# Cross-attention and mixture-of-experts block on eight cores: gate weights copied down the rows by transfers, four slots for the key and query parts, maxima copied by two engines

## The chip, the cores and the metric

One Trainium2 chip, all eight of its cores, one launch. The batch of 64 sequences is split eight ways, so each core computes 8 sequences on its own and no core waits for another. The metric is the device time in microseconds of the slowest core.

## What is computed

`x` is (64, 128, 128): 64 sequences of 128 tokens with 128 features. `ctx_1024` is (64, 77, 128). All data are fp32.

```python
x = x + attention(layernorm(x), ctx)          # 16 heads of 8 features, 77 keys, softmax over the keys
x = x + ffn(layernorm(x))

def ffn(xf):                                  # T x 128
    g = sigmoid(xf @ gate_w.T)                # T x 16 experts
    topv, topi = top_k(g, 4)
    combine = scatter(topv / sum(topv), topi) # T x 16, twelve zeros in each row
    h = silu(xf @ e_win) * (xf @ e_vin) * combine.T[:, :, None]   # 16 experts of 64 hidden features
    return (silu(xf @ ws_in) * (xf @ vs_in)) @ ws_out + h @ e_wout
```

## The kernel before

Nothing is scheduled automatically: for each engine a text (`PE_ORDER`, `ACT_ORDER`, `DVE_ORDER`, `SP_ORDER`, `POOL_ORDER`) lists stage names with an index, and the engine runs exactly that list. Semaphores join the lists.

**Attention** goes by sequence `n` = 0 to 7. `turn` transposes the context and the normalised tokens, `project` makes keys and queries, and `high` (ScalarE) and `low_qk` (VectorE) split them into a rounded part and a remainder in `qk_part`, which has two slots (`n % 2`). SyncE's `spread_high` and `spread_low` move the parts with three transfers per sequence into `kq`, head features on 32 rows each (`to_rows`). For sequence 0 `spread_k` and `spread_q` do it with three transfers each. GpSimd's `keys` builds the masked keys `kz`. `score` makes one quarter of the scores per index, `part_max` (VectorE) takes its maxima, `turn_max` transposes them, and `maxima` (ScalarE) copies four pieces of 4 rows into the query tile. `shifted` computes the scores once more, keys on the rows and the maximum subtracted, `expo` (ScalarE) takes the exponential, `attend` multiplies with the values `vz`, and `turn_heads`, `normalise`, `turn_normal`, `project_out`, `residual1` finish the sequence. The bias of the output projection (`load_o`, then `bias_rows` and `output_bias`) has to be ready before `attend:0`, and in TensorE's list `output_bias:0` stands ahead of `shifted:0`. `warm` is a matmul without use that keeps TensorE occupied.

**The feed-forward part** works on two groups `g` of four sequences (512 tokens). A piece `q` (0 to 17) is one tile of 128 hidden rows of one group: eight tiles hold two experts each, the ninth (pieces 0 and 17) is the shared expert. `hidden(q)` is 6 matmuls of 128x512 (three each for two products), then come `silu` (ScalarE, for the first four pieces `tanh` and VectorE's `gated`), `times_value` (VectorE), `weigh` (VectorE, only on the 16 pieces with experts), `round_hidden` (ScalarE), `low` (GpSimd, but VectorE for piece 17) and `down(q)`, 3 more matmuls of 128x512 that add up in `acc_ps`. Two pairs of PSUM banks take the products of `hidden` in turn.

**The gate.** VectorE makes the weights `comb` with the tokens on the rows. `turn_comb` transposes them, so that the 16 experts lie on rows. `weigh` needs each expert's row of 512 weights on the 64 rows of that expert's hidden features. The kernel before gets this from TensorE: `comb_turned` (ScalarE) rounds the turned weights, `comb_low` (VectorE) adds the remainder on rows 64 to 79, and `weights(q)` multiplies with `pick`, a matrix of zeros and ones that VectorE's `round_pick` builds at the start, one matmul of 128x512 per piece, into `comb_ps` or `exp_ps`. `weigh` reads its factor from that bank.

SyncE's list ends with the loads of the feed-forward weights (`load_w`); after it only the three stores of the output follow.

Of the kernel before, what the change touches and what calls it, by code (L numbers as in the profile page):

```python
# [37 lines left out]
QUART = 4  # L38
# [27 lines left out]
LOW_AT, COMB = 64, 64 + EXPERTS  # L66
# [23 lines left out]
warm:0 warm:0 warm:0 warm:0 first_turn_k:0 warm:0 first_project_k:0 warm:0 turn:0 warm:0 project:0 turn:1 warm:0  # L90
warm:0 warm:0 warm:0 project:1 project_v:0 warm:0 warm:0 warm:0 warm:0 warm:0 warm:0 project_v:1 warm:0 turn:2
warm:0 warm:0 project:2 score:0 score:1 warm:0 warm:0 score:2 warm:0 project_v:2 score:3 warm:0 turn:3 turn_max:0
warm:0 project:3 output_bias:0 warm:0 warm:0 shifted:0 shifted:1 score:4 project_v:3 score:5 shifted:2 score:6
turn:4 score:7 warm:0 project:4 turn_max:1 attend:0 score:8 score:9 project_v:4 shifted:3 turn_heads:0 shifted:4
turn:5 score:10 turn_normal:0 score:11 shifted:5 project_out:0 project:5 turn_max:2 attend:1 project_v:5 score:12
score:13 turn_heads:1 shifted:6 shifted:7 turn_normal:1 score:14 score:15 shifted:8 project_out:1 turn:6 warm:0
turn_max:3 attend:2 project:6 score:16 turn_heads:2 shifted:9 shifted:10 score:17 turn_normal:2 shifted:11
project_v:6 score:18 project_out:2 score:19 attend:3 turn:7 turn_max:4 score:20 score:21 project:7 turn_heads:3
score:22 shifted:12 turn_normal:3 shifted:13 score:23 shifted:14 project_out:3 score:24 turn_max:5 attend:4 score:25
turn_ffn:0 turn_ffn:1 shifted:15 score:26 turn_ffn:2 turn_ffn:3 shifted:16 shifted:17 turn_heads:4 score:27 gate:0  # L100
turn_max:6 turn_normal:4 attend:5 score:28 shifted:18 project_out:4 turn_heads:5 score:29 shifted:19 turn_normal:5
project_v:7 score:30 project_out:5 shifted:20 score:31 hidden:0 turn_max:7 attend:6 hidden:1 shifted:21 turn_ffn:4
turn_heads:6 turn_comb:0 shifted:22 hidden:2 shifted:23 turn_normal:6 down:0 weights:1 attend:7 weights:2 hidden:3
turn_heads:7 turn_ffn:5 project_out:6 down:1 weights:3 turn_normal:7 hidden:4 project_out:7 down:2 hidden:5 hidden:6
weights:4 weights:5 turn_ffn:6 turn_ffn:7 hidden:7 gate:1 weights:6 hidden:8 hidden:9 weights:7 down:3 down:4
weights:8 hidden:10 hidden:11 hidden:12 turn_comb:1 down:5 down:6 hidden:13 weights:9 weights:10 down:7 down:8
weights:11 weights:12 hidden:14 hidden:15 weights:13 weights:14 down:9 down:10 down:11 down:12 weights:15 weights:16
hidden:16 hidden:17 turn_sum:0 down:13 down:14 down:15 down:16 down:17 turn_sum:1 turn_sum:2
"""
ACT_ORDER = """  # L110
first_turned_k:0 norm1:0 first_high_k:0 turned:0 norm1:1 high:0 turned:1 high:1 values:0 norm1:2 turned:2 norm1:3
high:2 values:1 norm1:4 values:2 norm1:5 turned:3 maxima:0 high:3 norm1:6 expo:0 values:3 expo:1 turned:4 expo:2
high:4 maxima:1 heads_out:0 values:4 norm1:7 expo:3 turned:5 heads_turned:0 expo:4 expo:5 high:5 maxima:2
heads_out:1 split_high:0 expo:6 values:5 heads_turned:1 expo:7 expo:8 turned:6 maxima:3 heads_out:2 high:6 norm2:0
expo:9 expo:10 heads_turned:2 expo:11 values:6 split_high:1 heads_out:3 turned:7 maxima:4 high:7 expo:12
heads_turned:3 expo:13 expo:14 norm2:1 maxima:5 norm2:2 heads_out:4 norm2:3 expo:15 ffn_in:0 expo:16 expo:17
gate_exp:0 maxima:6 heads_turned:4 heads_out:5 expo:18 heads_turned:5 expo:19 split_high:2 expo:20 tanh:0 maxima:7
norm2:4 round_hidden:0 tanh:1 heads_out:6 expo:21 values:7 comb_turned:0 expo:22 tanh:2 expo:23 round_hidden:1
heads_out:7 norm2:5 tanh:3 heads_turned:6 round_hidden:2 heads_turned:7 silu:4 silu:5 norm2:6 silu:6 norm2:7
# [12 lines left out]
part_max:16 part_max:17 part_max:18 residual1:2 stats2:2 tail_values:6 part_max:19 part_max:20 part_max:21
one_over:3 normalise:3 part_max:22 low_qk:7 mean2:2 part_max:23 residual1:3 stats2:3 mean2:3 part_max:24 part_max:25
split_low:1 part_max:26 one_over:4 part_max:27 normalise:4 gate_den:0 gate_value:0 gate_top:0 part_max:28
residual1:4 one_over:5 normalise:5 part_max:29 gate_best:0 part_max:30 residual1:5 stats2:4 part_max:31 gate_rest:0
mean2:4 gate_keep:0 gated:0 times_value:0 tail_values:7 split_low:2 gate_comb:0 gated:1 times_value:1 one_over:6
comb_low:0 stats2:5 normalise:6 mean2:5 gated:2 times_value:2 weigh:1 weigh:2 gated:3 one_over:7 residual1:6
normalise:7 times_value:3 weigh:3 stats2:6 residual1:7 mean2:6 stats2:7 mean2:7 times_value:4 times_value:5
times_value:6 weigh:4 weigh:5 weigh:6 times_value:7 gate_den:1 gate_value:1 gate_top:1 times_value:8 times_value:9
gate_best:1 weigh:7 weigh:8 times_value:10 gate_rest:1 gate_keep:1 gate_comb:1 times_value:11 comb_low:1  # L140
times_value:12 weigh:9 weigh:10 times_value:13 weigh:11 weigh:12 weigh:13 times_value:14 times_value:15 weigh:14
weigh:15 times_value:16 weigh:16 times_value:17 residual2:0 low:17 residual2:1 residual2:2
# [15 lines left out]
def build(nc, x_d, ctx_d, ident_d, qkv_d, out_w_d, win_d, vin_d, wout_d, out_d):  # L158
    with ExitStack() as ctx:
# [15 lines left out]
        def front_of(n):  # L175

            return comb_ps if n == 1 else front
# [13 lines left out]
        def unit_bank(j):  # L191
            return (score_ps, hin_ps, vin_ps)[j]
# [26 lines left out]
        def second(q):  # L219

            return q >= SECOND and q % 2 == 1

        def last_in_bank(q):

            return max((p for p in range(q) if second(p) == second(q)), default=None)

        def hin_bank(q):
            return front if second(q) else hin_ps

        def vin_bank(q):  # L230
            return back if second(q) else vin_ps

        def comb_bank(q):
            return exp_ps if second(q) else comb_ps

        def mxT_ps(n):

            return hin_ps[:, 0:TOK] if early(n) else score_ps[:, KW:KW + TOK]
# [581 lines left out]
        def _(pe):  # L820
# [78 lines left out]
            def shifted(i):  # L899
# [4 lines left out]
                if c == 0:  # L904
                    pe.wait_ge(mxT_ok, n + 1)
# [215 lines left out]
```

## Time and profile before

| | before |
|---|---|
| time, median of 2 runs | 113.09 us (112.73 to 113.45) |
| profiled execution, its own time | 113.97 us |
| span of its slowest core (core 7) | 112.2 us; all cores 109.3 to 112.2 |
| TensorE busy | 104.0 us (93%) |
| VectorE busy | 76.4 us (68%) |
| ScalarE busy | 76.2 us (68%) |
| GpSimd busy | 65.4 us (58%) |
| transfers | 7.06 MB; the SyncE queue's packets took 26.1% of 16 engines' span |

The span runs from a core's first to its last instruction; the time is 1.8 us longer than it. The profile is of core 7. Busy time of TensorE is overlapped: matmuls of 128x512 last about 395 ns each and start about 234 ns apart when nothing holds them up. In the 40 slices of the page TensorE stands at 9 tenths or more from slice 8 to slice 37 without a break, the transfer engines are nearly idle from slice 19 to slice 37, and the granted clock of TensorE reads 5 in two slices (8 and 9) and 9 in the others.

### The profile page before, as it was taken

How to read it: one execution, taken by the hardware profiler on the slowest of the kernel's cores; microseconds unless marked ns; L12 is line 12 of the kernel's file. 1: busy time of each engine (PE TensorE's matmuls, PEld its weight loads, DVE VectorE, ACT ScalarE, POOL GpSimd, SP SyncE). 2: the span in 40 equal slices, each digit the busy share in tenths (PEclk: the TensorE clock that was granted, in tenths of full speed). 3: DMA queues.
4: the chain of work that ended last, by engine and by line, in shares of the span. 5: the costliest groups of instructions: out<-in, count | busy, mean ns of one | idle time of the engine just before them, and what ended most of it. 6: DMA issues, size and time to landing. Idle time of an engine off the chain costs nothing.

```text
span 112.2 us, 2406 instructions; the slowest of 8 cores (109.3 to 112.2 us)
## 1 busy us (share of the span) xinstructions
PE 104.0 (93%) x806; PEld 86.7 (77%) x806; DVE 76.4 (68%) x205; ACT 76.2 (68%) x183; POOL 65.4 (58%) x94
## 2 busy tenths in 40 slices
PE   3899985999999999999999999999999999999970
PEld 3689973998978897888787867877888868887740
DVE  5579776263857686966779895867569469275921
ACT  4164578256999899999779957487995566745420
POOL 7395668879009871959803634452941964989400
PEclk9999999558999999999999999999999999999998
DMA  3862599510726733293000000000000000000023
GB/s 78 234 178 81 137 161 145 162 40 0 211 52 117 213 94 55 64 180 107 6 0 0 6 0 3 0 0 0 3 6 0 0 0 0 0 0 0 10 83 94
DMA packets 12955, 7.06 MB, mean 63 GB/s; under 512 B 1168, under 2 KB 12944, under 8 KB 12944
## 3 DMA queue, kind: packets, MB, share of 16 engines
q1 hardware_dynamic: 12656, 6.57, 26.1%
q10 hardware_dynamic: 288, 0.36, 1.0%
q8 instruction: 6, 0.10, 0.4%
q14 instruction: 5, 0.04, 0.1%
HBM read 3.31 MB, written 0.52 MB: 34 GB/s over the span
## 4 chain that ended last, share of the span: by engine, by line
PE 62%; ACT 11%; DMA 7%; issue 5%; DVE 5%; SPq 5%; POOL 1%; DVEq 0%; POOLq 0%; ACTq 0%
PE exp_ps L913 4%; PE acc_ps L1030 4%; PE acc_ps L1032 4%; PE acc_ps L1031 4%; PE back L932 4%; DMA x_s<-in_x 3%; DMA out_w_s<-in_out_w 3%; PE score_ps L888 3%; PE comb_ps L913 2%; PE comb_ps L1014 2%; ACT pT L579 2%; ACT kq L568 2%; PE hin_ps L997 2%; PE vin_ps L997 2%; PE vin_ps L999 2%
## 5 line engine op out<-in xcount | busy, mean ns | idle before, releaser
L496 POOL TENSOR_TENSOR hid_lo<-hid,hid_hi 128x512 fp32r<-128x512 f32 x17 | 22.2, 1320 | 11.7 <-ACT hid_hi L621 11.6
L374 POOL TENSOR_TENSOR kz<-kq,ident_s 100x1024 fp32r<-100x1024 f32 (+1 forms) x14 | 17.7, 1285 | 5.7 <-DMA kq<-qk_part 5.7
L621 ACT CAST hid_hi<-hid 128x512 fp32r<-128x512 f32 x18 | 10.6, 621 | 6.1 <-DVE hid L803 6.1
L834 PE MATMUL acc_ps<-mx 128*128 128x128 f32 x58 | 12.3, 348 | 1.9 <-POOL mx L444 1.9
L693 DVE TENSOR_REDUCE mx<-score_ps 128x4 f32<-128x312 f32 x20 | 9.5, 477 | 6.4 <-PE score_ps L889 6.2
L834 PEld LDWEIGHTS acc_ps<-mx 128*128 128x128 f32 x58 | 10.5, 254 | 1.9 <-POOL mx L444 1.9
L579 ACT ACTIVATE pT<-exp_ps 128x512 f32<-128x512 f32 (+1 forms) x15 | 9.0, 599 | 3.1 <-PE exp_ps L913 2.9
L487 POOL TENSOR_SCALAR ve<-mv 128x1 f32<-128x1 f32 x8 | 1.8, 228 | 14.4 <-DVE mv L732 13.7
L913 PE MATMUL exp_ps<-kq,kz 100*128 100x128 f32 (+1 forms) x60 | 9.2, 279 | 0.1
L932 PE MATMUL back<-pT,vz 128*32 128x128 f32 x256 | 8.6, 276 | 0.0
L803 DVE TENSOR_TENSOR hid<-hid,comb_ps 128x512 f32<-128x512 f32 x10 | 6.8, 685 | 2.3 <-PE comb_ps L1014 2.1
L913 PEld LDWEIGHTS exp_ps<-kq,kz 100*128 100x128 f32 (+1 forms) x60 | 7.6, 186 | 0.7 <-ACT pT L579 0.4
L888 PE MATMUL score_ps<-kz,kq 96*128 96x256 f32 x20 | 7.7, 384 | 0.2 <-ACT kq L568 0.2
L932 PEld LDWEIGHTS back<-pT,vz 128*32 128x32 f32 x256 | 6.5, 109 | 1.5 <-issue 1.0
L1030 PE MATMUL acc_ps<-hid_hi,wout_hi 128*128 128x512 f32 x18 | 7.6, 423 | 0.0
L1031 PE MATMUL acc_ps<-hid_lo,wout_hi 128*128 128x512 f32 x18 | 7.1, 392 | 0.0
L1032 PE MATMUL acc_ps<-hid_hi,wout_lo 128*128 128x512 f32 x18 | 7.1, 392 | 0.0
L798 DVE TENSOR_TENSOR hid<-ga,vin_ps 128x512 f32<-128x512 f32 x7 | 4.8, 688 | 2.8 <-ACT ga L614 1.4
L798 DVE TENSOR_TENSOR hid<-ga,back 128x512 f32<-128x512 f32 x7 | 4.8, 683 | 2.5 <-ACT ga L614 2.2
L568 ACT CAST kq<-hin_ps 4x128 fp32r<-4x128 f32 x24 | 6.2, 256 | 0.5
L803 DVE TENSOR_TENSOR hid<-hid,exp_ps 128x512 f32<-128x512 f32 x6 | 4.1, 683 | 2.7 <-PE exp_ps L1014 2.7
L693 DVE TENSOR_REDUCE mx<-vin_ps 128x4 f32<-128x312 f32 x12 | 5.7, 472 | 0.3 <-PE vin_ps L889 0.3
(193 smaller groups left out, 306.1 us busy)
## 6 DMA issues: line engine op xcount, KB each, us to landing
kq<-qk_part SPq DMA_DIRECT2D x21, 128.0 KB, 3.5
x_s<-in_x SPq DMA_DIRECT2D x3, 128.0 KB, 4.3
ctx_s<-in_ctx SPq DMA_DIRECT2D x3, 128.0 KB, 4.2
win_f<-in_win SPq DMA_DIRECT2D x1, 320.0 KB, 6.8
vin_f<-in_vin SPq DMA_DIRECT2D x1, 320.0 KB, 4.5
wout_f<-in_wout SPq DMA_DIRECT2D x1, 320.0 KB, 3.6
win_f<-in_win SPq DMA_DIRECT2D x1, 256.0 KB, 4.1
vin_f<-in_vin SPq DMA_DIRECT2D x1, 256.0 KB, 3.3
```

The source lines that it names most:

```text
L374: last = eng.tensor_tensor(kz[:, n % 4, :, c0:c0 + QUART * w].rearrange("p u (l k) -> p u l k", l=QUART), kp[:, n % 4, :, k0:k0 + w].bitca ...
L496: pool.tensor_tensor(hid_lo[:, s, :], hid[:, s, :], hid_hi[:, s, :].bitcast(F32), ALU.subtract).then_inc(pool_lo_ok, 1)
L579: act.activation(pT[rows, n % 2, 4 * c:4 * c + 4, :], exp_bank(n, c)[rows, :].rearrange("p (t q) -> p t q", t=4), ACT.Exp, scale=SCALE).th ...
L693: dve.tensor_reduce(mx[:, n, u, 0:QUART], score_bank(n, u)[:, 0:KW].rearrange("p (l k) -> p l k", l=QUART), AX.X, ALU.max).then_inc(mx_par ...
L803: dve.tensor_tensor(hid[:, q % HBUF, :], hid[:, q % HBUF, :], comb_bank(q)[:, :], ALU.mult).then_inc(dve_hid_ok, 1)
L834: pe.matmul(acc_ps[:, c:c + TOK], ident if n else zeros, ident if n else zeros, start=True, stop=True)
L888: pe.matmul(by_head[:, :, 0:MAIN], qa[0:PARTS, s, u, :], kz[0:PARTS, s, u, 0:KM], start=True, stop=True)
L913: last = pe.matmul(exp_bank(n, c)[0:w, 128 * t:128 * t + 128], kz[:, s, u, c0:c0 + w], qa[:, s, u, :], start=True, stop=True)
L932: last = pe.matmul(pv_ps[VC * g:VC * g + VC, TOK * half:TOK * half + TOK], vz[:, s4, PAIRS * tail + t, :], pT[:, s, 8 + t // 2 if tail els ...
L1030: pe.matmul(acc_ps[:, :], wout_hi[:, w], hid_hi[:, s, :], start=(p == 0), stop=False, skip_group_check=True)
L1031: pe.matmul(acc_ps[:, :], wout_hi[:, w], hid_lo[:, s, :], start=False, stop=False, skip_group_check=True)
L1032: pe.matmul(acc_ps[:, :], wout_lo[:, w], hid_hi[:, s, :], start=False, stop=(p == HT - 1), skip_group_check=True).then_inc(wout_mm, 1)
```

## The change

1. **Gate weights.** `pick`, `round_pick`, `comb_low` and the 16 `weights` matmuls are gone. `comb_turned` copies the 16 turned rows unrounded. A new SyncE stage `send_w(q)` issues two transfers for each of the 16 pieces with experts; each reads one row of `combT` (512 values, 2 KB) and writes it to 64 rows of `spread_w`, which has four slots. `weigh` reads its factor from `spread_w` in SBUF.
2. **Banks.** `comb_ps` and `exp_ps` are free of weights and become a third pair for `hidden` from piece 5 on. The last transposes of the sums use `exp_ps` and `comb_ps`.
3. **Four slots** for `qk_part` and its semaphores. `xln2` shares the memory of `xln`. Sequence 3 uses `comb_ps` as its front bank, as sequence 1 does.
4. **Maxima.** ScalarE copies two of the four pieces, a new VectorE stage `maxima_b` the other two.
5. **All five order texts are new.** `load_o:0` stands behind `spread_k:0`, ahead of `spread_high:1` and `spread_q:0`. `down:1` stands behind `hidden:8` (before: behind `hidden:3`).

```diff
+            def send_w(q):
+                g, w, s = q // HT, routed(q), routed(q) % WBUF
+                sp.wait_ge(combT_ok, g + 1)
+                if w >= WBUF:
+                    sp.wait_ge(dve_hid_ok, w - WBUF + 1)
+                for l in range(128 // HID):
+                    e = 128 // HID * tile(q) + l
+                    sp.dma_start(spread_w[HID * l:HID * l + HID, s, :],
+                                 group_of(combT, g)[e:e + 1, :].unsqueeze(1).to_broadcast([1, HID, FT])).then_inc(w_in[s], 16)
...
             def weigh(q):
-                dve.wait_ge(comb_mm, routed(q) + 1)
+                dve.wait_ge(w_in[routed(q) % WBUF], 32 * (routed(q) // WBUF + 1))
                 dve.wait_ge(hv_ok, q + 1)
-                dve.tensor_tensor(hid[:, q % HBUF, :], hid[:, q % HBUF, :], comb_bank(q)[:, :], ALU.mult).then_inc(dve_hid_ok, 1)
+                dve.tensor_tensor(hid[:, q % HBUF, :], hid[:, q % HBUF, :], spread_w[:, routed(q) % WBUF, :], ALU.mult).then_inc(dve_hid_ok, 1)
...
             def hin_bank(q):
-                return front if second(q) else hin_ps
+                return (hin_ps, front, exp_ps)[pair(q)]
...
             def comb_turned(g):
                 act.wait_ge(combT_mm, g + 1)
-                nc.scalar.copy(group_of(combT, g), group_bank(g)[0:COMB, :]).then_inc(combT_hi, 1)
+                nc.scalar.copy(group_of(combT, g), group_bank(g)[0:EXPERTS, :]).then_inc(combT_ok, 1)
...
             def maxima(n):
...
-                for u in range(QUART):
+                for u in range(QUART // 2):
                     last = nc.scalar.copy(qa[PARTS:AROWS, n % 4, u, :], mxT_ps(n)[QD * u:QD * u + QUART, :])
...
+            def maxima_b(n):
+                dve.wait_ge(mxT_mm, n + 1)
+                if n >= 4:
+                    dve.wait_ge(expin_mm, 3 * (n - 3))
+                for u in range(QUART // 2, QUART):
+                    last = dve.tensor_copy(qa[PARTS:AROWS, n % 4, u, :], mxT_ps(n)[QD * u:QD * u + QUART, :])
+                last.then_inc(mxT_b_ok, 1)
...
-load:0 load:1 load:2 load:3 load:4 spread_k:0 spread_q:0 spread_high:1 spread_low:1 load_o:0 spread_high:2
+load:0 load:1 load:2 load:3 load:4 spread_k:0 load_o:0 spread_high:1 spread_q:0 spread_low:1 spread_low:2
```

## Rows read from the trace of the kernel before

**Rows 1.** Spans and granted clock of the cores
```profile
core 6: 109.9 us, clock 1.000
core 7: 112.2 us, clock 0.967
```

**Rows 2.** Windows of core 7: busy us (instructions) by engine, then TensorE clock, DMA share, GB/s
```profile
30.00:40.00 10.00, 9.81 (x127) 8.36 (x125) 6.93 (x21) 9.41 (x29) 5.98 (x7) 1.00 0.56 132
85.00:90.00 5.00, 5.00 (x25) 4.05 (x24) 3.31 (x15) 3.28 (x7) 3.37 (x3) 1.00 0.00 0
95.00:100.00 5.00, 5.00 (x23) 4.06 (x22) 3.00 (x6) 2.77 (x6) 4.97 (x5) 1.00 0.00 0
```

**Rows 3.** Chain of work in order of time (start us, us, what), stage of the second group
```profile
97.41 0.24 PE exp_ps L1014
97.65 0.23 PE comb_ps L1014
97.89 0.24 PE acc_ps L1030
```

**Rows 4.** Timeline of SyncE's queue, first 15 us
```profile
7.08 1.92 SPq L394 DMA_DIRECT2D kq<-qk_part  x3
9.72 1.81 SPq L400 DMA_DIRECT2D kq<-qk_part  x3
13.64 0.58 SPq L430 DMA_DIRECT2D out_w_s<-in_out_w  x1
```

**Rows 5.** Timeline of VectorE and of TensorE around the first shifted scores
```profile
6.97 2.46 DVE L677 CAST pick<-ident_s 80x1024 fp32r<-80x1024 f32 x1
17.34 1.70 DVE L646 COPY bv_rep<-out_w_s 128x128 f32<-128x128 f32 x1 [1.14 <-DMA out_w_s<-in_out_w]
...
20.13 1.09 PE L913 MATMUL exp_ps<-kq,kz 100*128 100x128 f32 x4
```

**Rows 6.** Windows of the first stage, core 7
```profile
16.00:18.00 2.00, 1.45 (x9) 1.10 (x9) 0.86 (x2) 1.73 (x7) 0.94 (x1) 1.00 1.16 168
18.00:20.00 2.00, 0.91 (x5) 0.91 (x6) 1.38 (x3) 1.15 (x4) 1.47 (x2) 0.85 1.20 184
24.00:26.00 2.00, 2.00 (x12) 2.00 (x12) 0.97 (x2) 0.98 (x3) 1.44 (x1) 0.50 0.02 4
```

**Rows 7.** Groups of instructions on the page: busy us, mean ns, idle before and its releaser
```profile
L568 ACT CAST kq<-hin_ps 4x128 fp32r<-4x128 f32 x24 | 6.2, 256 | 0.5
L496 POOL TENSOR_TENSOR hid_lo<-hid,hid_hi 128x512 fp32r<-128x512 f32 x17 | 22.2, 1320 | 11.7 <-ACT hid_hi L621 11.6
L803 DVE TENSOR_TENSOR hid<-hid,comb_ps 128x512 f32<-128x512 f32 x10 | 6.8, 685 | 2.3 <-PE comb_ps L1014 2.1
```

**Rows 8.** Timelines of ScalarE and VectorE: turned weights, first and last weighing
```profile
63.85 0.58 ACT L601 CAST combT<-acc_ps 80x512 fp32r<-80x512 f32 x1
...
67.18 0.69 DVE L803 TENSOR_TENSOR hid<-hid,comb_ps 128x512 f32<-128x512 f32 x1
...
103.62 0.69 DVE L803 TENSOR_TENSOR hid<-hid,comb_ps 128x512 f32<-128x512 f32 x1
```

**Rows 9.** DMA issues of the page: count, KB each, median us to landing
```profile
kq<-qk_part SPq DMA_DIRECT2D x21, 128.0 KB, 3.5
kq<-qk_part SPq DMA_DIRECT2D x3, 64.0 KB, 2.2
```

**Rows 10.** Half-microsecond windows while SBUF-to-SBUF transfers ran alone, core 7
```profile
41.50:42.00 0.50, 0.50 (x16) 0.45 (x18) 0.50 (x2) 0.45 (x3) 0.40 (x2) 1.00 0.95 219
42.50:43.00 0.50, 0.50 (x15) 0.23 (x7) 0.44 (x2) 0.50 (x1) 0.00 (x0) 1.00 0.84 100
```

**Rows 11.** Timelines of GpSimd and VectorE where both read two SBUF tiles
```profile
61.20 1.34 DVE L652 TENSOR_TENSOR wout_lo<-wout_f,wout_hi 128x1152 fp32r<-128x1152 f32 x1
...
61.95 1.73 POOL L496 TENSOR_TENSOR hid_lo<-hid,hid_hi 128x512 fp32r<-128x512 f32 x1 [1.12 <-ACT hid_hi L621]
...
105.04 1.29 POOL L496 TENSOR_TENSOR hid_lo<-hid,hid_hi 128x512 fp32r<-128x512 f32 x1 [1.43 <-ACT hid_hi L621]
...
105.59 1.29 DVE L808 TENSOR_TENSOR hid_lo<-hid,hid_hi 128x512 fp32r<-128x512 f32 x1
```

More of the change, by code:

```diff
@@ L89 @@
 PE_ORDER = """
[L90 to L108, printed above, removed]
+warm:0 warm:0 warm:0 warm:0 first_turn_k:0 warm:0 first_project_k:0 warm:0 turn:0 warm:0 turn:1 project:0 project:1
@@ new lines @@
+warm:0 warm:0 warm:0 project_v:0 warm:0 project_v:1 turn:2 warm:0 warm:0 turn:3 project:2 project:3 warm:0 warm:0
+warm:0 project_v:2 score:0 score:1 output_bias:0 warm:0 score:2 score:3 turn:4 project_v:3 warm:0 turn_max:0
+project:4 warm:0 warm:0 shifted:0 shifted:1 warm:0 score:4 score:5 shifted:2 project_v:4 score:6 score:7 attend:0
+score:8 turn_max:1 score:9 turn:5 turn_heads:0 score:10 shifted:3 shifted:4 turn_normal:0 score:11 shifted:5
+project_out:0 project:5 score:12 turn_max:2 attend:1 project_v:5 score:13 score:14 turn_heads:1 shifted:6 score:15
@@ new lines @@
+turn:6 turn_normal:1 shifted:7 shifted:8 score:16 project:6 score:17 project_out:1 attend:2 turn_max:3 score:18
+project_v:6 turn_heads:2 score:19 shifted:9 turn:7 turn_normal:2 shifted:10 score:20 shifted:11 score:21
+project_out:2 project:7 score:22 turn_max:4 attend:3 score:23 shifted:12 turn_heads:3 shifted:13 shifted:14
+turn_normal:3 score:24 warm:0 project_out:3 project_v:7 score:25 turn_max:5 attend:4 score:26 shifted:15 shifted:16
+score:27 turn_heads:4 shifted:17 turn_ffn:0 turn_ffn:1 turn_ffn:2 turn_max:6 turn_ffn:3 turn_normal:4 attend:5
@@ new lines @@
+score:28 shifted:18 project_out:4 turn_heads:5 gate:0 score:29 turn_normal:5 shifted:19 score:30 project_out:5
+shifted:20 score:31 hidden:0 turn_max:7 attend:6 turn_comb:0 shifted:21 hidden:1 shifted:22 turn_heads:6 shifted:23
+hidden:2 turn_normal:6 attend:7 turn_ffn:4 turn_ffn:5 project_out:6 turn_heads:7 hidden:3 turn_normal:7 down:0
+project_out:7 hidden:4 hidden:5 hidden:6 turn_ffn:6 turn_ffn:7 hidden:7 gate:1 hidden:8 down:1 down:2 hidden:9
+turn_comb:1 down:3 hidden:10 hidden:11 down:4 down:5 down:6 down:7 hidden:12 hidden:13 down:8 hidden:14 hidden:15
@@ L109 @@
+hidden:16 down:9 down:10 down:11 down:12 turn_sum:0 hidden:17 down:13 down:14 down:15 down:16 down:17 turn_sum:1
+turn_sum:2
 """
 ACT_ORDER = """
[L111 to L119, printed above, removed]
@@ L134 @@
[L134 to L142, printed above, removed]
+preset:0 stats1:0 mean1:0 stats1:1 mean1:1 first_low_k:0 stats1:2 stats1:3 mean1:2 mean1:3 stats1:4 stats1:5 mean1:4
@@ L175, in front_of @@
         def front_of(n):
-            return comb_ps if n == 1 else front
+            return comb_ps if n in (1, 3) else front
         def turn_ps(n):
@@ L217, in small_ps, with pair @@
             return group_bank(g)[:, GROUP * EXPERTS * c:GROUP * EXPERTS * c + GROUP * EXPERTS].rearrange("p (b e) -> p b e", b=GROUP)
-        def second(q):
-            return q >= SECOND and q % 2 == 1
+        def pair(q):
+            return (q - SECOND + 1) % 3 if q >= SECOND else 0
+        LAST_THIRD = max(q for q in range(PIECES) if pair(q) == 2)
         def last_in_bank(q):
-            return max((p for p in range(q) if second(p) == second(q)), default=None)
+            return max((p for p in range(q) if pair(p) == pair(q)), default=None)
         def hin_bank(q):
-            return front if second(q) else hin_ps
+            return (hin_ps, front, exp_ps)[pair(q)]
         def vin_bank(q):
-            return back if second(q) else vin_ps
-        def comb_bank(q):
-            return exp_ps if second(q) else comb_ps
+            return (vin_ps, back, comb_ps)[pair(q)]
         def mxT_ps(n):
@@ L427, in load_w @@
                 sp.dma_start(by_tile(dst)[:, part], src[part].rearrange("t p c -> p t c")).then_inc(done, 16)
+            def send_w(q):
[7 more added lines that the diff above has]
+                                 group_of(combT, g)[e:e + 1, :].unsqueeze(1).to_broadcast([1, HID, FT])).then_inc(w_in[s], 16)
             def load_o(n):
                 sp.dma_start(out_w_s[:, :], out_w_d).then_inc(o_in, 16)
-            run(SP_ORDER, (spread_k, spread_q, spread_high, spread_low, load, load_o, load_w))
+            run(SP_ORDER, (spread_k, spread_q, spread_high, spread_low, load, load_o, load_w, send_w))
             for j, (g, c) in enumerate(UNITS):
@@ L999, in hidden @@
                     pe.matmul(ps[:, :], lo[:, w], group_of(f_hi, g), start=False, stop=True).then_inc(done, 1)
-            def weights(q):
-                g, p = divmod(q, HT)
-                if p == (0 if g else 1):
-                    pe.wait_ge(combT_ok, g + 1)
-                    if g == 0:
-                        pe.wait_ge(pick_set, 1)
-                last = max((r for r in range(q) if second(r) == second(q) and routed(r) is not None), default=None)
-                if last is not None:
-                    pe.wait_ge(dve_hid_ok, routed(last) + 1)
-                else:
-                    pe.wait_ge(exp_ok, 3 * NB)
-                k = tile(q)
-                pe.matmul(comb_bank(q)[:, :], pick[:, 128 * k:128 * k + 128], group_of(combT, g), start=True, stop=True
-                          ).then_inc(comb_mm, 1)
             def down(q):
@@ L1048, in _ @@
             run(PE_ORDER, (warm, output_bias, first_turn_k, first_project_k, turn, project, project_v, score, turn_max, shifted, attend, turn_heads, turn_normal, project_out,
-                           turn_ffn, gate, turn_comb, hidden, weights, down, turn_sum))
+                           turn_ffn, gate, turn_comb, hidden, down, turn_sum))
 def constants():
```

150 lines of the change are left out of this document (83 added, 67 removed).

## The prediction

> **What bounds the kernel now.** I read the spans and clocks of the cores first. Core 7 sets the time with 112.2 us at a mean clock of 0.967, while core 6 with the full clock needs 109.9 [rows 1]. The two run the same program, so about 2.3 us of the slowest core hang on the clock. The sum below is made against core 7's own execution (span 112.2 us, time 113.97 us, so 1.8 us around it), and the difference is then taken off the median of 113.09 us.
>
> Next the windows. In the feed-forward stage TensorE is busy without a gap, 5.00 of 5 us, at full clock, and the transfer engines stand at 0.00; VectorE and ScalarE have a third free, GpSimd from a third to nothing [rows 2]. The chain of waits in the same stage runs through matmul after matmul, 0.23 to 0.24 us apart, and the two `weights` matmuls are links of it like any other [rows 3]. So from about 66 to 108 us the time is the number of 128x512 matmuls times 0.234 us, and taking a matmul out shortens the stage as long as nothing else becomes later. In the attention stage TensorE is at 98% and ScalarE at 94% [rows 2], so ScalarE alone can give little there. The first 26 us are another matter: TensorE falls to 1.45 and then 0.91 of 2 us, and after it to half clock (the lower level, 1.2 GHz), in which 24 to 26 us still lie [rows 6]. What it waits for is the bias: the transfer of `out_w_s` is issued at 13.64 [rows 4], VectorE copies it from 17.34 to 19.04 after an idle 1.14 us, and the first shifted scores start at 20.13 [rows 5].
>
> **The change part by part.**
>
> *Matmuls of the weights.* 16 instructions times 0.234 us = 3.7 us off the chain [rows 3]. VectorE also loses `comb_low` (two of about the length of a weighing, 0.69) and the 2.46 us of `pick` [rows 5]. Lower bound of the gain 0 (if another engine takes over at once), upper bound 3.7. I take 3.7, as no other engine is full over the whole stage.
>
> *Transfers in their place.* 32 transfers of 64 rows x 2 KB = 128 KB each, 4.2 MB. Issuing: the queue's issues take about 0.61 us each (1.81 and 1.92 us for three) [rows 4], 32 x 0.61 = 19.5 us on SyncE, which has nothing else from 50 to 105 us. Latency: the same size, SBUF to SBUF on the same queue, lands 3.5 us after issue, half the size 2.2 [rows 9]. A slot is free again four weighings later, which is 4 x 9 x 0.234 = 8.4 us, against 2 x 0.61 + 3.5 = 4.7 us for a refill: hidden, with 3.7 us in hand. Moving the data: with these transfers alone the engines moved 219 GB/s at a share of 0.95 and, in the slowest window, 100 at 0.84 [rows 10], that is 0.6 to 1.3 us for 131 KB. What counts is the limit: between the copy of the turned weights (end 64.4) and the last weighing (103.6) [rows 8] lie 39.2 us, some 35.5 when shortened, and 35.5 / 32 = 1.1 us is all that one transfer may take. The fast row is inside, the slow one just outside. No row shows a transfer that reads one single row of SBUF. The bounds are 0.6 us (nothing paid) and one engine's share of the best rate for each transfer (below, 9.6 us at 219 / 16 = 13.7 GB/s); I take the rate of rows 10, as queue, size and kind are the same, so 0.
>
> *Hand-over.* Before, the first weighing comes at 67.18, 2.75 us after the copy's end [rows 8]. After it needs two issues and a landing, 1.2 + 3.5 = 4.7 us, 2.0 later. The cover is that `down:1` now stands behind `hidden:8`, five pieces more of 1.4 us. Without it the stage would lose the 2.0 us. Bounds 0 and 2.0; I take 0.5, as the twelve norm, heads and residual steps around it have to fit the same queue of VectorE.
>
> *Weighing out of SBUF.* `weigh` now reads two SBUF tiles beside GpSimd's `low`, which also reads two. The rows show what that costs: GpSimd's 1.29 us became 1.73 where it started at 61.95 beside VectorE's `wout_lo` (to 62.54), and VectorE's `low:17`, with fewer elements than `wout_lo` needs 1.34 us for by less than half, took 1.29 us at 105.59 beside GpSimd's to 106.33 [rows 11]. They go one after the other. One piece then has 1.32 + 0.69 = 2.0 us of this shared resource [rows 7] against 9 x 0.234 = 2.1 us of TensorE: it fits, barely. Bounds: nothing, and a full wait of 1.32 us for VectorE on each piece, which makes its piece 0.69 + 0.69 + 1.32 = 2.7 us against 2.1, 16 x 0.6 = 9.6 us, less what the idle half of the first group takes up (GpSimd there has 3.37 of 5 us, in the second 4.97 [rows 2]), so about 4.8. I take 0.5.
> The Trainium skill says the same of the cause (SBUF — State Buffer, section "Who interferes with whom"): a VectorE instruction with two SBUF inputs and a GpSimd instruction that reads SBUF exclude each other. The trace agrees, with the 1.73 us. It speaks against this change; a PSUM factor, as before, does not collide.
>
> *Maxima.* ScalarE gives up 16 copies of 0.256 us = 4.1 us, VectorE takes 16; for 4x128 no VectorE row stands, the same 0.26 is my estimate. TensorE's idle part at 30 to 40 us is 0.2 us in 10 [rows 2], so between 0 and 0.6 us come back; I take 0.3.
>
> *Start.* `load_o` goes out behind `spread_k`, at about 9.0 instead of 13.64 [rows 4]: the bias is there 4.6 us sooner, and the first shifted scores no longer wait for it but for the maxima, whose copies end near 18.2. That is up to 1.9 us. If TensorE's hole at 16 to 20 us closes and with it the half clock, up to 2.3 us more [rows 1, 6]. Against it stands that `spread_q` is moved behind `load_o` and `spread_high:1`, two issues of 0.6 us, so the first scores come up to 1.2 us later, and the new text puts other warm matmuls. Bounds: a loss of 1.2 and a gain of 4.2. I take a gain of 2.0. Four slots, the third pair of banks and the shared `xln` change waits that the chain does not show; 0.
>
> Sum: 112.2 - 3.7 + 0.5 + 0.5 - 0.3 - 2.0 = 107.2 us span, 109.0 with the 1.8 around it, 5.0 below its own 113.97. Off the median: 113.09 - 5.0 = **108.1 us**.
>
> **The rivals.**
>
> *A. One row as a source is slow (slower than before).* All 16 engines read the same row. If that row gives only what one of them moves, 219 / 16 = 13.7 GB/s at the rate of rows 10 (or 9.6 us a transfer), the 32 transfers need 306 us one after the other; if the two pairs of rows in flight serve together, half, 153 us. With the start at 64.4 and 8.6 us behind the last weighing [rows 8] that is 226 to 379 us. A softer form decides too: each 0.1 us over 1.1 costs 3.2 us. For it: every transfer in the trace reads or writes many rows, so nothing speaks against it, and the third of three narrow transfers was down to 100 GB/s. Against it: transfers onto 32 rows ran as fast as 219 GB/s. I give it 0.25: 0.05 for a soft form up to 140 us, 0.05 up to 175, 0.15 beyond.
> The Trainium skill has this rule (SBUF — State Buffer, section "Door 1: The DMA port swizzle"): four neighbouring rows share one port of about 27 GB/s. By it a transfer would take an estimated 4.8 us, 32 of them 154 us, and the kernel would stand near 227 us. No run here shows it yet.
>
> *B. VectorE and GpSimd in turn.* The 4.8 us above are paid; with the 3.7, 2.0 and 0.3 gained it comes to about 112 us. For it: 4.97 of 5 us on GpSimd at 95 to 100 us. Against it: TensorE needs 2.1 us per piece anyway. 0.16.
>
> *C. The start loses instead of gaining and the hand-over is late.* The idle hole and the half clock stay or grow (1.2 us worse), the first weights are 2.0 late: 113.1 - 3.7 + 1.2 + 2.0 + 0.5 = about 113 us. 0.11.
>
> *Forecast: hidden transfers.* 0.48, its own range 104.5 to 111.
>
> **How the numbers follow.** A difference of 2% is about what a measurement of this kernel can tell from none. Faster by over 2% (under 110.8): 0.46 of the forecast, 0.04 of B. Within 2%: 0.02, 0.10 of B and 0.06 of C. Slower: 0.02 of B, 0.05 of C, 0.25 of A. Together 0.50, 0.18, 0.32. The range begins at 104.5 (front gain of 4.2, and about 1.5 us from the third pair), leaving out 0.05, and ends at 175, leaving out 0.15 of A.
>
> **What would show it.** Right: no 128x512 matmul between `hidden` and `down` but theirs, TensorE's windows full at 70 to 100 us, the transfers of `spread_w` landing within 3.5 us or so, idle time of `weigh` not released by a DMA, GpSimd's `low` above 1.32 us on average, the first shifted scores before 18.5 us and the clock above 0.97. Wrong by A: `weigh` idle behind `spread_w<-combT` for many microseconds in every piece and landing times that grow. Wrong by B: VectorE's `weigh` at 1 to 2 us each and TensorE idle behind GpSimd's `hid_lo`. Wrong by C: the clock at half for more than 8 us.

## The result, and the profile after

The kernel after takes 204.92 us (median of 11 runs, 204.13 to 205.65) against 113.43 us before; the ratio is 1.814, with a 95% interval of 1.808 to 1.820. The change costs 92 us. All eight cores are alike, with spans of 199.7 to 203.3 us. The ratios here and below compare fast executions alone, while the median of 113.43 us also holds some in which cores of one die were a few per cent slower at a lower clock.

The page of the slowest core (core 4), its parts 1, 2, 4, 5 and 6:

```profile
span 203.3 us, 2392 instructions; the slowest of 8 cores (199.7 to 203.3 us)
PE 113.1 (56%) x776; PEld 89.1 (44%) x776; DVE 76.0 (37%) x217; ACT 73.1 (36%) x167; POOL 64.3 (32%) x94
...
DMA  5547935433008989896998888889889799798511
GB/s 153 145 110 145 164 86 142 131 97 103 0 5 27 29 30 39 27 29 38 36 28 39 32 27 26 51 28 28 44 26 29 46 28 28 42 29 27 22 52 52
...
SPq 54%; PE 18%; DMA 9%; issue 6%; ACT 4%; DVE 4%; POOL 2%; POOLq 1%; DVEq 0%
...
L508 POOL TENSOR_TENSOR hid_lo<-hid,hid_hi 128x512 fp32r<-128x512 f32 x17 | 21.6, 1271 | 96.0 <-ACT hid_hi L633 96.0
L810 DVE TENSOR_TENSOR hid<-hid,spread_w 128x512 f32<-128x512 f32 x16 | 11.3, 706 | 101.5 <-DMA spread_w<-combT 101.5
...
spread_w<-combT SPq DMA_DIRECT2D x32, 128.0 KB, 15.2
kq<-qk_part SPq DMA_DIRECT2D x21, 128.0 KB, 3.3
```

Three things are to be seen. The engines have about as much work as before: `weigh` takes 706 ns a piece and `hid_lo` 1271 ns, where [rows 7] have 685 and 1320. Their idle time is new, 101.5 us before `weigh`, all of it released by `spread_w<-combT`. And the transfer engines read mostly 8 or 9 tenths busy in slices 13 to 37, while they move 26 to 51 GB/s. Before the change a share of 0.95 stood for 219 GB/s [rows 10]. A busy share of the transfer engines says that packets are open, not how fast data move.

The windows of core 4 (busy us and instructions of TensorE, its weight loads, VectorE, ScalarE, GpSimd, then clock, DMA share, GB/s) answer to [rows 2]:

```profile
70.00:80.00 10.00, 3.57 (x9) 2.59 (x9) 2.11 (x7) 0.79 (x2) 2.32 (x4) 0.57 0.90 34
...
160.00:180.00 20.00, 9.32 (x29) 6.73 (x30) 3.87 (x6) 2.84 (x5) 3.80 (x3) 0.67 0.87 33
```

TensorE is no longer the bound: it is busy for 3.57 of 10 us. Its granted clock is low in these windows (0.57 and 0.67), but a faster clock could not fill time in which it has nothing to do.

The instructions on `spread_w` (duration min/median/max in ns, first and last start):

```profile
L438 SPq DMA_DIRECT2D spread_w<-combT x32: 562/4386/4799, 59.5 to 178.0; - x32
L810 DVE TENSOR_TENSOR hid<-hid,spread_w x16: 691/693/915, 71.4 to 193.2; 128x512 f32<-128x512 f32 x16
...
DMA to landing us min/median/max: 7.0/15.2/17.6
```

From the first issue at 59.5 to the last weighing at 193.2 lie 133.7 us, which is 4.18 us for each of the 32 transfers, or 31 GB/s. The queue's issue itself takes 4.39 us in the median, where the transfers of [rows 4] took 0.6. It lasts about as long as a transfer does here, as if the queue waited until the transfer engines had room; what it waits for inside is not shown. That is why the chain puts 54% on SyncE's queue (SPq). The timeline of VectorE in that kernel shows the weighings in pairs:

```profile
128.96 0.69 DVE L810 TENSOR_TENSOR hid<-hid,spread_w 128x512 f32<-128x512 f32 x1 [4.27 <-DMA spread_w<-combT]
138.71 0.69 DVE L810 TENSOR_TENSOR hid<-hid,spread_w 128x512 f32<-128x512 f32 x1 [9.05 <-DMA spread_w<-combT]
...
144.94 0.69 DVE L810 TENSOR_TENSOR hid<-hid,spread_w 128x512 f32<-128x512 f32 x1 [4.35 <-DMA spread_w<-combT]
154.61 0.69 DVE L810 TENSOR_TENSOR hid<-hid,spread_w 128x512 f32<-128x512 f32 x1 [8.97 <-DMA spread_w<-combT]
```

The steps are 9.8, 6.2 and 9.7 us, with two transfers in each. Two pieces use four experts, so four neighbouring rows of `combT`, and then come the next four. The experiments below take this pattern apart.

### The profile page after: what moved, and what is told of

It is laid out like the page before. It is cut to its first block, busy times and chain, and to the rows that moved or that the text cites. A ratio compares the mean times of both kernels' runs of the same rounds, so it can differ in the third digit from the quotient of the medians.

```text
span 203.3 us, 2392 instructions; the slowest of 8 cores (199.7 to 203.3 us)
## 1 busy us (share of the span) xinstructions
PE 113.1 (56%) x776; PEld 89.1 (44%) x776; DVE 76.0 (37%) x217; ACT 73.1 (36%) x167; POOL 64.3 (32%) x94
## 4 chain that ended last, share of the span: by engine, by line
SPq 54%; PE 18%; DMA 9%; issue 6%; ACT 4%; DVE 4%; POOL 2%; POOLq 1%; DVEq 0%
SPq L438 54%; DMA spread_w<-combT 7%; PE back L941 3%; DMA x_s<-in_x 2%; PE exp_ps L922 2%; PE acc_ps L841 1%; PE comb_ps L922 1%; PE score_ps L896 1%; POOL rs L492 1%; PE front L877 1%; PE hin_ps L965 1%; DVE vin_lo L663 1%; PE front L869 1%; ACT xln L569 1%; POOLq L160 1%
## 5 line engine op out<-in xcount | busy, mean ns | idle before, releaser
L508 POOL TENSOR_TENSOR hid_lo<-hid,hid_hi 128x512 fp32r<-128x512 f32 x17 | 21.6, 1271 | 96.0 <-ACT hid_hi L633 96.0
L810 DVE TENSOR_TENSOR hid<-hid,spread_w 128x512 f32<-128x512 f32 x16 | 11.3, 706 | 101.5 <-DMA spread_w<-combT 101.5
L1027 PE MATMUL acc_ps<-hid_hi,wout_hi 128*128 128x512 f32 x18 | 10.3, 571 | 21.2 <-POOL hid_lo L508 21.2
L1010 PE MATMUL comb_ps<-f_hi,vin_hi 128*128 128x512 f32 x4 | 2.4, 594 | 25.8 <-DVE hid L805 25.8
L1010 PE MATMUL vin_ps<-f_hi,vin_hi 128*128 128x512 f32 x9 | 5.2, 578 | 20.0 <-DVE hid L805 13.7
L1027 PEld LDWEIGHTS acc_ps<-hid_hi,wout_hi 128*128 128x128 f32 x18 | 4.7, 260 | 24.8 <-POOL hid_lo L508 23.8
L1010 PEld LDWEIGHTS vin_ps<-f_hi,vin_hi 128*128 128x128 f32 x9 | 2.3, 252 | 22.0 <-DVE hid L805 14.9
L841 PE MATMUL acc_ps<-mx 128*128 128x128 f32 x44 | 9.9, 356 | 1.9 <-POOL mx L456 1.9
L1029 PE MATMUL acc_ps<-hid_hi,wout_lo 128*128 128x512 f32 x18 | 9.4, 525 | 0.0
L1028 PE MATMUL acc_ps<-hid_lo,wout_hi 128*128 128x512 f32 x18 | 9.4, 521 | 0.0
L1010 PE MATMUL hin_ps<-f_hi,win_hi 128*128 128x512 f32 x9 | 4.8, 538 | 5.4 <-DVE ga L793 5.4
## 6 DMA issues: line engine op xcount, KB each, us to landing
spread_w<-combT SPq DMA_DIRECT2D x32, 128.0 KB, 15.2
```

Of the source, the lines that this page charges most:

```text
L508: pool.tensor_tensor(hid_lo[:, s, :], hid[:, s, :], hid_hi[:, s, :].bitcast(F32), ALU.subtract).then_inc(pool_lo_ok, 1)
L810: dve.tensor_tensor(hid[:, q % HBUF, :], hid[:, q % HBUF, :], spread_w[:, routed(q) % WBUF, :], ALU.mult).then_inc(dve_hid_ok, 1)
L841: pe.matmul(acc_ps[:, c:c + TOK], ident if n else zeros, ident if n else zeros, start=True, stop=True)
L1010: pe.matmul(ps[:, :], hi[:, w], group_of(f_hi, g), start=True, stop=False)
L1027: pe.matmul(acc_ps[:, :], wout_hi[:, w], hid_hi[:, s, :], start=(p == 0), stop=False, skip_group_check=True)
L1028: pe.matmul(acc_ps[:, :], wout_hi[:, w], hid_lo[:, s, :], start=False, stop=False, skip_group_check=True)
```

## The experiments

The theory after the result was: one source row, or a few neighbouring ones, gives only about 30 GB/s. Its rivals were that transfers of this size to 64 rows are slow whatever they read, and that the new order or the collision of VectorE and GpSimd costs much.

**1. Sixty-four source rows.** Only the source changes:

```diff
-                                 group_of(combT, g)[e:e + 1, :].unsqueeze(1).to_broadcast([1, HID, FT])).then_inc(w_in[s], 16)
+                                 group_of(f_f, g)[HID * l:HID * l + HID, :]).then_inc(w_in[s], 16)
```

> The kernel after, but each of the 32 transfers reads 64 rows of f_f (one source row for each row written) in place of one row of combT written 64 times; sizes, destinations, queue and waits are the same. The weights are left out: the factor is not the gate weight. Theory 1 (the source row is the limit, 4.2 us a transfer in the kernel after): landing falls from 15.2 to 3 to 4 us, and the time to 106 to 112 us. Theory 2 (128 KB to 64 rows on this queue is slow whatever it reads): the time stays above 190 us. Theory 3 (the new order and VectorE against GpSimd cost much by themselves): 112 to 118 us with landing below 4 us.

Measured: 110.65 us (110.37 to 111.7). The tile's instructions:

```profile
L438 SPq DMA_DIRECT2D spread_w<-f_f x32: 461/579/1895, 59.8 to 92.8; - x32
L810 DVE TENSOR_TENSOR hid<-hid,spread_w x16: 681/692/1774, 64.6 to 100.4; 128x512 f32<-128x512 f32 x16
...
DMA to landing us min/median/max: 2.2/2.3/4.0
```

Count, size, destination and queue are those of the kernel after; 94 us are gone. (The factor is not the gate weight in this and the next four kernels; they show times, not results.) The landing falls from 15.2 to 2.3 us. The destination and the number of transfers are cleared, and so are the new order and the collision, as far as the 92 us go.

**2 and 3. Four rows, together or apart.** The source is `group_of(f_f, g)[0:4, :]` in one kernel and `[0:16:4, :]` in the other, each row written 16 times.

> The kernel after, but each transfer reads rows 0 to 3 of f_f, each written 16 times. The weights are left out. If each single row has its own limit, four rows give four times the rate: 1.0 us a transfer, time 106 to 125 us. If four neighbouring rows share one way out, the rate stays at that of one row or a little under: 4.0 to 4.8 us a transfer, time 190 to 225 us, since two ways never work side by side here. The transfer may also run on fewer engines than 16; the next kernel has the same number.

> The kernel after, but each transfer reads rows 0, 4, 8 and 12 of f_f, each written 16 times; only the step between the rows differs from the kernel with rows 0 to 3. The weights are left out. If neighbouring rows share one way out and rows four apart do not: four ways side by side, 1.1 to 1.6 us a transfer, time 108 to 125 us. If the number of engines used is the limit instead (four), this kernel and the one with rows 0 to 3 take the same time. The Trainium skill (SBUF — State Buffer, section on door 1, the DMA port swizzle) has rows 0 to 3 on one port and rows 4, 8, 12 on others.

Measured: 240.1 us together, 118.2 us apart. Rows 0 to 3:

```profile
L438 SPq DMA_DIRECT2D spread_w<-f_f x32: 537/3346/7403, 58.3 to 190.1; - x32
L810 DVE TENSOR_TENSOR hid<-hid,spread_w x16: 691/692/889, 70.9 to 228.2; 128x512 f32<-128x512 f32 x16
...
DMA  5539444500222222222222222222222222222211
GB/s 142 138 120 150 131 118 119 164 6 1 28 24 25 25 25 25 26 25 26 24 25 25 27 26 25 25 26 25 25 25 25 25 25 25 25 24 25 25 50 44
```

Rows 0, 4, 8, 12:

```profile
L438 SPq DMA_DIRECT2D spread_w<-f_f x32: 537/1043/1224, 59.4 to 99.1; - x32
L810 DVE TENSOR_TENSOR hid<-hid,spread_w x16: 683/722/1767, 64.1 to 106.2; 128x512 f32<-128x512 f32 x16
...
DMA  2776339995155436200002222222022222220203
GB/s 65 203 208 80 108 113 172 142 201 105 50 163 159 110 94 165 85 6 0 3 14 108 101 102 102 101 106 94 0 100 99 103 101 101 103 101 20 90 0 90
```

By the same count as above a transfer takes (228.2 - 58.3) / 32 = 5.3 us together, 25 GB/s, and at most (106.2 - 59.4) / 32 = 1.5 us apart, at least 90 GB/s. The pages say it more directly: 24 to 27 GB/s together, and 94 to 108 GB/s apart in the slices that are filled. Four rows next to each other are no faster than one; four rows four apart are about four times as fast. The only difference between the two kernels is the step. In both the transfer engines read 2 tenths busy, so both use about a quarter of the 16 engines (my estimate from this share), and the number of engines is not what separates them. The four neighbouring rows share one way out of SBUF.

This is the rule of the Trainium skill (SBUF — State Buffer, section "Door 1: The DMA port swizzle"): four neighbouring rows sit on one port of about 27 GB/s; the trace agrees, with 25.

**4. Sixteen rows on four ports.** The source is `group_of(f_f, g)[0:16, :]`, each row written 4 times.

> The kernel after, but each transfer reads rows 0 to 15 of f_f, each written 4 times. The weights are left out. By groups of four neighbouring rows sharing one way out this is four ways at once, as with rows 0, 4, 8, 12, but with sixteen rows: 1.2 to 1.5 us a transfer and 113 to 119 us. If the number of rows counted, sixteen rows would be four times as fast as four: 0.4 us, 107 to 111 us.

Measured: 119.93 us.

```profile
L438 SPq DMA_DIRECT2D spread_w<-f_f x32: 544/1255/1517, 59.7 to 102.3; - x32
L810 DVE TENSOR_TENSOR hid<-hid,spread_w x16: 684/1170/1676, 64.4 to 107.4; 128x512 f32<-128x512 f32 x16
...
DMA  3772349964264338000039999996089999990202
GB/s 78 229 193 65 110 133 151 150 167 99 58 183 143 90 95 231 13 6 0 3 40 99 103 101 97 98 100 80 13 103 97 100 98 99 98 99 11 89 0 89
```

(107.4 - 59.7) / 32 = 1.5 us, as with four rows on four ports. The transfer engines now read 9 tenths busy in place of 2, and still move no more than 97 to 103 GB/s in the filled slices. So four times as many rows, and by the share about four times as many engines, change nothing: the number of groups of four counts.

**5. One row per transfer, each expert in a group of its own.** Expert `e` reads row `4 * (e % 8) + 64 * (e // 8)` in place of row `e`.

> The kernel after with its 32 transfers of one source row each, but expert e reads row 4*(e mod 8) + 64*(e div 8) of f_f in place of row e of combT, so that no two experts read from the same four neighbouring rows. The weights are left out. Theory 'served one after the other': the engines take the transfers in order and each is limited by its own row, so spreading them over other rows changes nothing: about 4.2 us a transfer, 200 to 240 us. Theory 'neighbouring transfers share the way out': with two to four transfers in flight on different ways, they overlap: 2 us or less a transfer, 125 to 165 us.

Measured: 144.18 us.

```profile
L439 SPq DMA_DIRECT2D spread_w<-f_f x32: 473/1976/4027, 59.3 to 124.2; - x32
L811 DVE TENSOR_TENSOR hid<-hid,spread_w x16: 685/692/1587, 67.9 to 132.3; 128x512 f32<-128x512 f32 x16
...
DMA to landing us min/median/max: 5.8/7.9/9.8
```

(132.3 - 59.3) / 32 = 2.3 us a transfer, 57 GB/s, against 4.2 and 31. Transfers that wait on different ports do overlap, but only about twofold, although by the median landing three to four are under way at a time (an estimate, 7.9 us over 2.3), as in the kernel after (15.2 over 4.2). Why they don't overlap further is not shown. The overlap also explains the kernel after: it is a little faster than experiment 2 (4.2 against 5.3 us a transfer), presumably because transfers overlap where it goes from one group of four experts to the next. The steps of 9.8 and 6.2 us fit that, and so does its row of GB/s, which goes to and fro between 26 and 51. This is argued from the pattern, not tested.

**6. A version with sixteen source rows.** VectorE writes the weights eight times side by side, so that the same four transposes leave every expert on eight rows; one transfer per piece reads sixteen rows, eight apart, and writes all 128:

```diff
-                dve.tensor_tensor(comb[:, of(g), :], small_ps(g, 3), rsum[:, of(g)].unsqueeze(2).to_broadcast([TOK, GROUP, EXPERTS]),
-                                  ALU.mult).then_inc(comb_ok, 1)
+                if g:
+                    dve.wait_ge(combT_mm, 1)
+                for l in range(2):
+                    out = comb[:, :, 64 * l:64 * l + 64].rearrange("p n (c t) -> p n c t", c=8)
+                    kept = small_ps(g, 3)[:, :, l::2].unsqueeze(2).to_broadcast([TOK, GROUP, 8, 8])
+                    last = dve.tensor_tensor(out, kept, rsum[:, of(g)].unsqueeze(2).unsqueeze(3).to_broadcast([TOK, GROUP, 8, 8]), ALU.mult)
+                last.then_inc(comb_ok, 1)
...
+                t = tile(q)
+                sp.dma_start(spread_w[:, s, :], group_of(combT, g)[t:t + 121:8, :].unsqueeze(1).to_broadcast([16, 8, FT])).then_inc(w_in[s], 16)
```

> A version meant to compute the same as the kernel after: the weights are written eight times side by side (VectorE, two instructions of 256 elements in place of one of 64), so that after the same transposes each expert lies on eight rows, eight apart, and one transfer per piece reads 16 rows and writes 128 (256 KB, 16 transfers in place of 32). Source row theory: eight ways out side by side, under 2 us a piece, hidden under the 2.1 us of TensorE, time 106 to 112 us, below the kernel before if the re-planned order is as good as predicted. Rival (any repeated read of a row is slow, whatever row): over 130 us.

> The version with sixteen source rows once more, as the base for the kernel with extra matmuls on the same chip: 108.5 to 110 us.

> The version with sixteen source rows in five rounds against the kernel before, for an interval: 109.0 to 110.0 us, ratio 0.965 to 0.975.

Measured: 109.62, 109.57 and 109.63 us (the last from 109.25 to 110.06), with a ratio to the kernel before of 0.9719 (0.9683 to 0.9756) in the last run. It beats both kernels. In the last run's profile:

```profile
L437 SPq DMA_DIRECT2D spread_w<-combT x16: 529/550/1241, 60.1 to 91.1; - x16
L813 DVE TENSOR_TENSOR hid<-hid,spread_w x16: 680/692/1786, 64.9 to 98.9; 128x512 f32<-128x512 f32 x16
  DMA spread_w<-combT: 1.5, 2
...
DMA to landing us min/median/max: 2.9/3.6/6.4
```

256 KB land in 3.6 us, VectorE waits for them for 1.5 us in all (twice). To fetch the weights by transfers was sound; to read them from single rows was not.

**7. The sixteen matmuls back.** On that version, the first matmul of each routed `hidden` is issued twice.

> The version with sixteen source rows, with the first matmul of each routed piece's hidden product issued twice (the second overwrites the first): 16 more 128x512 matmuls, the number that the change took out. If the feed-forward stage is bound by TensorE, 16 x 0.234 = 3.7 us come back, 112.5 to 114 us. If VectorE and GpSimd, which now take turns, are the bound there, the extra matmuls hide: under 1.5 us.

Measured: 111.82 us, ratio to before 0.9885 (0.9837 to 0.9934). The matmuls cost 1.7% or 1.9 to 2.2 us, not 3.7 and not below 1.5: a little over half of their own time. So in the version of experiment 6 TensorE is not the bound throughout. Two of its windows:

```profile
70.00:80.00 10.00, 9.69 (x47) 7.57 (x45) 7.53 (x27) 9.85 (x17) 7.07 (x9) 1.00 0.26 56
80.00:90.00 10.00, 9.63 (x44) 7.91 (x45) 8.30 (x13) 5.92 (x12) 7.91 (x6) 1.00 0.63 141
```

ScalarE stands at 9.85 of 10 at 70 to 80 us, where it finishes the attention of the last sequences, and TensorE has gaps of 0.3 and 0.4 us. They are too small for the 1.5 to 1.8 us that are missing; where the rest hides is not shown.

**8. Weighing with one SBUF input.** `weigh` multiplies `hid` by a constant; the transfers still run.

> The version with sixteen source rows, with weigh multiplying hid by a constant instead of by spread_w: VectorE reads one SBUF tile there instead of two. The weights are left out of the result; the transfers still run, unread. If the collision of VectorE and GpSimd costs time (0.5 us in the prediction, up to 4.8), GpSimd's remainders go back from about 1.47 to 1.29 us each and the time falls by 0.5 to 2 us; if it is covered, the durations fall and the time stays within 0.5 us. The constant form may itself be quicker than 0.69 us on VectorE, which is one more reason for a fall and is read from its duration.

Measured: 109.32 us, ratio 0.9707 (0.9665 to 0.9748), no difference from 0.9719. The groups (busy us, mean ns), first with two SBUF inputs (the last run of experiment 6):

```profile
L506 POOL TENSOR_TENSOR hid_lo<-hid,hid_hi 128x512 fp32r<-128x512 f32 x17 | 24.5, 1460 | 13.1 <-ACT hid_hi L631 13.0
L813 DVE TENSOR_TENSOR hid<-hid,spread_w 128x512 f32<-128x512 f32 x16 | 14.4, 919 | 2.0 <-DMA spread_w<-combT 1.5
L1030 PE MATMUL acc_ps<-hid_hi,wout_hi 128*128 128x512 f32 x18 | 7.4, 411 | 0.3 <-POOL hid_lo L506 0.3
```

and with one:

```profile
L506 POOL TENSOR_TENSOR hid_lo<-hid,hid_hi 128x512 fp32r<-128x512 f32 x17 | 22.8, 1355 | 15.7 <-ACT hid_hi L631 15.7
L813 DVE TENSOR_SCALAR hid<-hid 128x512 f32<-128x512 f32 x16 | 10.0, 647 | 2.2 <-DMA spread_w<-combT 1.6
```

The collision is there: `weigh` at 919 ns on average where 692 is its median, `hid_lo` at 1460 against 1320 in [rows 7]. It makes about 6 us of longer work on two engines (an estimate from these four means), and next to none of it reaches the end: TensorE stands idle behind `hid_lo` for 0.3 us in all, where rival B has 4.8. The experiment alone is the weaker evidence. The constant form still stretches now and then (median 424, mean 647 ns), so the collision is lessened, not removed, and the two ratios can't tell a cost below about half a microsecond from none.

**9. The bias early, alone.** In the kernel before, `load_o:0` moves behind `spread_k:0`.

> The kernel before with one word of the SyncE order moved: the load of out_w_s goes out right behind spread_k, as in the kernel after. If the late bias holds the first shifted scores (theory of the prediction), they start 1 to 2 us before 20.1 and the time falls by 1 to 3 us. Rival: they wait for the maxima or the keys anyway and the three transfers behind it are 0.6 us late: 0 to +1 us.

Measured: 113.03 us, ratio 1.0043 (0.9991 to 1.0096). On the slowest core (core 2) the bias is issued at 9.78, and yet the first shifted scores start no sooner than in [rows 5]:

```profile
19.38 0.97 DVE L646 COPY bv_rep<-out_w_s 128x128 f32<-128x128 f32 x1
...
20.20 1.06 ACT L568 CAST kq<-hin_ps 4x128 fp32r<-4x128 f32 x4
...
21.36 0.64 PE L913 MATMUL exp_ps<-kq,kz 100*128 100x128 f32 x4
```

VectorE no longer waits for the bias, but ScalarE's copies of the maxima end at 21.26, 0.1 us before the scores start. This holds in part for the kernel before too. [Rows 5] are of core 7, where the bias came last; on cores 1, 2 and 4 of the same execution the scores start 0.1 us behind the last copy of the maxima. Over the eight cores they start between 19.4 and 20.9 us (median 20.2) before and between 19.3 and 21.4 us (median 20.3) with the early bias. So the bias and the chain of the first keys, scores and maxima come in at about the same time, and to bring one forward gains nothing.

**10. The maxima split, alone.** In the kernel before, `maxima_b` is put into VectorE's list at hand-picked places, the rest of the order kept.

> The kernel before with two of the four copies of turned maxima moved from ScalarE to VectorE and its order otherwise kept. By the prediction this gives 0.3 us (bounds 0 and 0.6); rival: VectorE's two copies come later in its list than ScalarE's would be done and hold the shifted scores, 0 to +3 us.

Measured: 128.24 us, ratio 1.138 (1.132 to 1.145), far outside both expectations. The windows of its slowest core show a TensorE with holes in the attention stage, and with them a low clock:

```profile
40.00:50.00 10.00, 7.54 (x80) 6.60 (x72) 5.90 (x16) 4.96 (x11) 5.70 (x7) 0.72 0.20 50
...
60.00:70.00 10.00, 8.98 (x69) 8.10 (x69) 4.95 (x21) 4.37 (x11) 3.46 (x6) 0.58 0.01 2
```

The groups of `maxima_b` (busy us, mean ns, idle before) and TensorE's longest wait (us, times, longest):

```profile
L693 DVE CAST kq<-hin_ps 4x128 fp32r<-4x128 f32 x12 | 3.5, 294 | 0.3
...
L693 DVE CAST kq<-score_ps 4x128 fp32r<-4x128 f32 x4 | 1.2, 294 | 1.7 <-PE score_ps L906 1.7
...
PEld comb_ps L923 <- issue: 3.5, 2, 2.7
```

So this doesn't price the split; it prices a wrong place in a hand-written order. The copies of `maxima_b` themselves take VectorE 0.29 us each, and VectorE stands idle ahead of them for 2.0 us in all. TensorE's longest waits are ahead of the shifted scores (L923), which need these copies. That fits the rival, that the copies stand too late in VectorE's list, but the profile names no releaser for these waits, and which of the eight places does it was not tried. What the split is worth in an order made for it stays open.

## Why the prediction was wrong

- **Matmuls of the weights, 3.7 us off.** Right in kind, too large: 1.9 to 2.2 us (experiment 7). The term took the stage as bound by TensorE from end to end; once the matmuls are out, it isn't.
- **Transfers in their place.** This is the step that failed. Its sentence was "I take the rate of rows 10, as queue, size and kind are the same, so 0". One transfer took 4.2 us, not the 0.6 to 1.3 of [rows 10]. The limit worked out beside it, 1.1 us for one transfer, was sound: (4.2 - 1.1) x 32 = 99 us, close to the 92 us that came. The price was taken from rows that were near in size and queue, but all of them read 128 rows; the one property in which the new transfer differs, the number of source rows, had no row at all. The count of issues (0.61 us each) failed with it: the median issue took 4.39 us.
- **The slots.** The refill of 4.7 us, taken as hidden, rested on a landing of 3.5 us; it was 15.2.
- **Rival A** named the side and the cause, a source that gives too little, with too small a chance (0.25). It took the limit for one of the single row (9.6 us a transfer); it is one of the group of four rows. Its sizes from the rows, 226 to 379 us, were too high, and the range ended at 175 us, short of the 204.9. By the port rule of the Trainium skill (SBUF — State Buffer, section "Door 1: The DMA port swizzle") the prediction's estimate was 4.8 us a transfer; the steps inside one group, 9.8 us for two, agree, and the sum of about 227 us is too high by what the groups overlap. The prediction put against it that transfers onto 32 rows ran at 219 GB/s, but that is a row about destinations and about eight groups of rows, not about one source group.
- **Weighing out of SBUF, 0.5 us.** The collision occurs as foreseen, 919 and 1460 ns; TensorE waits 0.3 us for `hid_lo` in all, so rival B falls. The 0.5 us of the sum is neither confirmed nor excluded.
- **Hand-over, 0.5 us.** In the version of experiment 6 the first weighing starts at 64.9 us, 4.8 us after the first issue, where 4.7 were worked out, and VectorE does not wait for it; its 1.5 us of waits come in the second group. What they cost at the end was not measured.
- **Start, 2.0 us gained.** Fell: the first shifted scores start at 20.6 us in the kernel after, 20.1 before, and the early bias alone gives nothing (experiment 9). The prediction read one core, on which the bias came last, and took the maxima to be ready near 18.2 us. In the kernel after, the bias is in time, but `spread_q` is issued at 11.79 in place of 9.72 us, and ScalarE and VectorE copy the maxima only from 19.84 us on. In the profiled runs of the kernel after and of experiment 6 the clock does not fall at 20 us; what that is worth the runs don't separate.
- **Maxima, 0.3 us.** Not settled.
- **With the transfers hidden** the forecast was 108.1 us. The version that hides them takes 109.6. The gain is 2.8%, about 3.2 us, where 5.0 were forecast. The matmuls give 1.9 to 2.2 of the 3.2 us; the 1.0 to 1.3 us that are left belong to some other part of the change (the third pair, the four slots, the maxima, the new order), and no run says to which.

## What to carry to other kernels

Before a transfer takes over work from an engine, ask what it reads: 128 KB out of one row of SBUF took 4.2 us and out of 64 rows about 0.6 (an estimate from the 210 GB/s of slice 24 on the page of experiment 1), with destination, size and queue the same. Where a row has to be copied down many rows, first give it several source rows in different groups of four (here by writing it eight times, eight rows apart, before a transpose that is done anyway). Rows 0, 4, 8 and 12 and rows eight apart over all 128 were tried, other spacings were not. A price from the nearest row of a trace holds only for the properties that the two share; when the new operation differs in one for which no row exists, the far bound deserves more than a quarter of the chance.

## What was not expected

- The issue of a transfer lasts longer where the transfers are slow: 4.39 us in the median in the kernel after, 1.04 with four ports, 0.58 with 64 rows. The chain of waits then names SyncE's queue (54%), and the true cause stands only in the idle time before `weigh`.
- The transfer engines' busy share was 0.87 at 33 GB/s (160 to 180 us) and 0.63 at 141 GB/s in experiment 6 (80 to 90 us). In experiments 2 and 3 it was 2 tenths in both, at 25 and about 100 GB/s.
- Single-row transfers on different ports overlapped only about twofold (57 against 25 to 31 GB/s), while one transfer that spans four ports reached at least 90 GB/s.
